# A four-layer graph network on one core: index lists copied two groups ahead, and five moves in the order of the work

## The diff under test

- GpSimd copies the window of index lists for the next four groups two groups before it needs it, and waits for that copy only when it gets there. The last groups of each loop are written out (`tail=2`).
- In layer 3 the scatter runs ten groups behind the fetch instead of eight.
- In layer 3 TensorE's row copy `rows3` stands first in a step, ahead of the projection.
- SyncE writes the geometry in 49 pieces, four groups behind the row dump, in place of ScalarE's one transfer. ScalarE issues the loads of the first two node tiles and of the short last tile at its start.
- In the sums of layer 2 the flags' loads stand six groups, the results' stores sixteen groups behind the row copies for the scatter.
- The weights' preparation on VectorE moves behind the first part of the first sort, and the short tile of the last 160 nodes into waits at the end of the sorts, with buffers of its own. Layer 0's scores start one node tile later (`SCORE_AT`).

```diff
-            def window(name, phase, into, tables, g, k, down=False):
+            def window(name, into, tables, g, down=False):
...
                 last.then_inc(S(name), 1)
-                hold(S(name), k + 1 + phase * WINDOWS)
+
+            def window_for(name, phase, used, tag, both, turn, tables, g, s, k, down=False):
+
+                if s == 0:
+                    if isinstance(g, int) and g == 0:
+                        window(name, both[turn], tables, g, down)
+                    hold(S(name), k + 1 + phase * WINDOWS)
+                if s == 2 and not (isinstance(g, int) and g + 2 >= NG):
+                    hold(used.sem(3), used.after(tag, 3, k))
+                    window(name, both[1 - turn], tables, g + 2, down)
...
-                         (put("l3", put_o, lambda s, c: wide[:, s, c, 0:F]), 8)], unroll=2 * UNROLL)
+                         (put("l3", put_o, lambda s, c: wide[:, s, c, 0:F]), 10)], unroll=2 * UNROLL, tail=2)
...
-            steps(pe, [(turn_sums("l3"), 5), (turn_msg("l3", "l3_unfanned"), 3), (project3, 1), (rows3, 0)])
+            steps(pe, [(rows3, 0), (turn_sums("l3"), 5), (turn_msg("l3", "l3_unfanned"), 3), (project3, 1)])
...
+            def dump_geo(g, s, k):
+
+                if isinstance(g, int) and g == 0:
+                    sp.wait_ge(S("geo_made"), 1)
+                here = bass.ds(g * GC, GC)
+                sp.dma_start(ex[:, here, 2 * F:EW], geo_o[:, here, :]).then_inc(S("geo_out"), 16)
+
+            steps(sp, [(dump, 0), (dump_geo, 4)], n=OC // GC)
...
-            steps(sp, [(put_rows, 0), (flags("l2", flag_row(cont_d[1]), "l2_scanned"), 0), (results("l2", 1), 10)])
+            steps(sp, [(put_rows, 0), (flags("l2", flag_row(cont_d[1]), "l2_scanned"), 6), (results("l2", 1), 16)])
...
+            for t in range(2):
+                base_in(t, t, 0)
+            act.dma_start(short_x, x[BT * P * BJ:, :].rearrange("(p j) f -> p j f", j=BL)).then_inc(S("short_in"), 16)
             act.wait_ge(S("squares"), 1)
             act.activation(len1[:, :, 0], len1[:, :, 1], ACT.Sqrt).then_inc(S("lengths"), 1)
-            act.wait_ge(S("geo_made"), 1)
-            act.dma_start(edge_x.rearrange("(p c) k -> p c k", c=OC)[:, :, 2 * F:EW], geo_o[:, :, :]).then_inc(S("geo_out"), 16)
...
-            act.wait_ge(S("weights_made"), 1)
-            for t in range(2):
-                base_in(t, t, 0)
-            act.dma_start(short_x[0:BR // BL, :], x[BT * P * BJ:, :].rearrange("(p j) f -> p (j f)", j=BL)).then_inc(S("short_in"), 16)
             beside = ahead()
```

More of the change, by code:

```diff
@@ L41 @@
 BL = 5
-BASE_USES = [len(range(t, BT + 1, 2)) for t in range(2)]
+BASE_USES = [len(range(t, BT, 2)) for t in range(2)]
 BASE1_LINKS, BASE2_LINKS = 13, 4
 COPY_P, COPY_J = 17, 120
-SCORE_AT, TILE_SCORES = 14, 2
+SCORE_AT, TILE_SCORES = 15, 2
 AHEAD = 8
@@ L195, in weave, with steps @@
                 running.remove(entry)
-def steps(eng, stages, n=NG, start=0, stop=None, unroll=UNROLL):
+def steps(eng, stages, n=NG, start=0, stop=None, unroll=UNROLL, tail=0):
     stages = [s if isinstance(s[0], tuple) else (s,) for s in stages]
@@ L207, in steps @@
     first = -(-(deep + 4) // unroll) * unroll
-    last = n // unroll * unroll
+    last = (n - tail) // unroll * unroll
     def step(t, at):
@@ L378, in build @@
         w3_d = zs_flat.rearrange("p (k m) -> p k m", k=16)
-        *base_f, bof, bmf, brf, short_x = carve(kept_g[:, :, :].rearrange("p c k -> p (c k)"),
-                                                (2 * BJ * F,) * 3 + (2 * BJ * 2 * F, 24 * BJ, 8 * BJ, BL * F))
+        *base_f, bof, bmf, brf, scf, sqf, sof, smf, srf = carve(kept_g[:, :, :].rearrange("p c k -> p (c k)"),
+                                                (2 * BJ * F,) * 3 + (2 * BJ * 2 * F, 24 * BJ, 8 * BJ, BL * F, BL * F, 2 * BL * F, 12 * BL, 4 * BL))
+        short_x, short_q = (t[0:BR // BL, :].rearrange("p (j f) -> p j f", f=F) for t in (scf, sqf))
+        short_o = sof[0:BR // BL, :].rearrange("p (q j f) -> p q j f", q=2, f=F)
+        short_s, short_r = (t[0:BR // BL, :].rearrange("p (t j) -> p t j", j=BL) for t in (smf, srf))
         bx, bc, bsq = (t.rearrange("p (s j f) -> p s j f", s=2, j=BJ) for t in base_f)
@@ L467, in dump @@
                 sp.dma_start(ex[:, bass.ds(g * GC, GC), 0:2 * F], row[:, s, :, 0:2 * F]).then_inc(rows_kept.sem(s), 16)
-            steps(sp, [(dump, 0)], n=OC // GC)
+            def dump_geo(g, s, k):
[4 more added lines that the diff above has]
+            steps(sp, [(dump, 0), (dump_geo, 4)], n=OC // GC)
             def flags(tag, table_row, used, down=False):
@@ L526, in _ @@
                 sp.wait_ge(S(f"base_out{b}"), 32 * BASE_USES[b])
+            sp.wait_ge(S("short_out"), 32)
             steps(sp, [(flags("l0", flag_row(cont_d[0]), "l0_scanned"), 0),
@@ L601, in load @@
                         hold(rows_kept.sem(s), rows_kept.after(tag, s, k))
-                    if s == 0:
-                        window("win", phases.index(tag), win[:, turn], [rows for _, rows, _ in sources], g, k, down)
+                    window_for("win", phases.index(tag), rows_in, tag, (win[:, 0], win[:, 1]), turn, [rows for _, rows, _ in sources], g, s, k, down)
                     slot = FEW - 1 - s if down else s
@@ L619, in store @@
                         hold(S(f"{tag}_done"), g + 1)
-                    if s == 0:
-                        window("win_put", layers.index(tag), win_p[:, turn].unsqueeze(1), [rows], g, k)
+                    window_for("win_put", layers.index(tag), rows_out, tag, (win_p[:, 0].unsqueeze(1), win_p[:, 1].unsqueeze(1)), turn, [rows], g, s, k)
                     for c in range(GC):
@@ L636, in fetch_x0 @@
                 hold(rows_kept.sem(s), rows_kept.after("x0", s, k))
-                if s == 0:
-                    window("win", 0, win[:, turn], (src_o, dst_o), g, k)
+                window_for("win", 0, rows_in, "x0", (win[:, 0], win[:, 1]), turn, (src_o, dst_o), g, s, k)
                 for j in range(2):
@@ L643, in fetch_x0 @@
                             .then_inc(rows_in.sem(s), 16)
-            steps(pool, [(fetch_x0, 0)], n=OC // GC, unroll=2 * UNROLL)
+            steps(pool, [(fetch_x0, 0)], n=OC // GC, unroll=2 * UNROLL, tail=2)
             pool.wait_ge(S("orders_made"), 1)
-            pool.wait_ge(S("geo_out"), 16)
+            pool.wait_ge(S("geo_out"), 16 * (OC // GC))
             def all_kept(tag):
@@ L653, in _ @@
             all_kept("x0")
-            steps(pool, [(fetch("l0", [(edge_x, edge_s[:, 0, :], 0)], ["l0_turned"]), 0)], unroll=2 * UNROLL)
+            steps(pool, [(fetch("l0", [(edge_x, edge_s[:, 0, :], 0)], ["l0_turned"]), 0)], unroll=2 * UNROLL, tail=2)
             pool.wait_ge(S("puts_made"), 1)
@@ L662, in _ @@
             pool.wait_ge(S("l0_turned"), NG)
-            steps(pool, [(fetch("geo", [(res_g, edge_s[:, 1, :], 0)], []), 0)], unroll=2 * UNROLL)
+            steps(pool, [(fetch("geo", [(res_g, edge_s[:, 1, :], 0)], []), 0)], unroll=2 * UNROLL, tail=2)
             all_kept("geo")
@@ L666, in _ @@
                 pool.wait_ge(S(f"base_out{b}"), 32 * BASE_USES[b])
+            pool.wait_ge(S("short_out"), 32)
             results_out("l0")
@@ L678, in rotate1 @@
                 last.then_inc(S("l1_rotated"), 1)
-            steps(pool, [(fetch("l1", [(states[0:U_D, :], kept_g[:, :, AT_1], 0), (states[0:U_D, :], get_d[:, :], F)], ["l1_coupled"]), 0), (rotate1, 1)], unroll=2 * UNROLL)
+            steps(pool, [(fetch("l1", [(states[0:U_D, :], kept_g[:, :, AT_1], 0), (states[0:U_D, :], get_d[:, :], F)], ["l1_coupled"]), 0), (rotate1, 1)], unroll=2 * UNROLL, tail=2)
             all_kept("l1")
             results_out("l1")
-            steps(pool, [(fetch("l2", [(states[0:U_D + EP, :], kept_g[:, :, AT_2], 0)], ["l2_products"], True), 0)], unroll=2 * UNROLL)
-            steps(pool, [(put("l0", put_a, lambda s, c: row[:, s, c, 0:F]), 0)], unroll=2 * UNROLL)
+            steps(pool, [(fetch("l2", [(states[0:U_D + EP, :], kept_g[:, :, AT_2], 0)], ["l2_products"], True), 0)], unroll=2 * UNROLL, tail=2)
+            steps(pool, [(put("l0", put_a, lambda s, c: row[:, s, c, 0:F]), 0)], unroll=2 * UNROLL, tail=2)
             settled("l0")
@@ L970, in hold @@
                 act.sem_inc(S("tick"), 1)
-            act.wait_ge(S("squares"), 1)
-            act.activation(len1[:, :, 0], len1[:, :, 1], ACT.Sqrt).then_inc(S("lengths"), 1)
-            act.wait_ge(S("geo_made"), 1)
-            act.dma_start(edge_x.rearrange("(p c) k -> p c k", c=OC)[:, :, 2 * F:EW], geo_o[:, :, :]).then_inc(S("geo_out"), 16)
-            def root(out_t, in_t, done):
-                act.activation(out_t, in_t, ACT.Sqrt).then_inc(done, 1)
+            x_base, s_base, o_base = (t[0:BT * P * BJ, :].rearrange("(t p j) f -> t p (j f)", p=P, j=BJ) for t in (x, states, out))
             def base_in(g, s, k):
@@ L984, in base_in, with root @@
```

(103 more changed lines are left out.)

## The program it belongs to

```python
x = _layernorm(x + _L0_gnn_ref(x, edge_index, ...))   # attention, softmax over the edges of a source
x = _layernorm(x + _L1_gnn_ref(x, edge_weight, edge_attr_3, edge_index, ...))  # equivariant message, radial MLP
x = _layernorm(x + _L2_gnn_ref(x, edge_index, ...))   # attention, softmax over the edges of a destination
x = _layernorm(x + _L3_gnn_ref(x, edge_attr_3, edge_index, ...))
# layer 3, per edge: msg = x[src][:, :, None] * Y[:, None, :]   (32 x 16 harmonics)
#                    agg = segment_sum(msg, dst); out = agg.reshape(n, -1) @ W + b
return x
```

## The kernel as it stood

| | |
|---|---|
| median of 3 runs | 2968.0 us (2960.31 to 2970.01) |
| the profiled execution | 2965.76 us, span 2963.4 us |
| TensorE busy | 1701.7 us (57%) |
| VectorE busy | 2095.7 us (71%) |
| ScalarE busy | 521.3 us (18%) |
| GpSimd busy | 2078.7 us (70%) |
| chain that ended last | VectorE 36%, issue 24%, GpSimd 18%, TensorE 12%, transfers 4% |

### One profiled run, no edit

The page is one execution under the profiler, slowest core; times in us unless marked ns, Lnnn a source line. Parts: engine busy times, 40 slices in busy tenths (PEclk is TensorE's granted clock), DMA queues, the critical chain, the costliest instruction groups (busy, mean ns, idle before and its releaser), DMA issues.

```text
span 2963.4 us, 35391 instructions
## 1 busy us (share of the span) xinstructions
PE 1701.7 (57%) x7305; PEld 1320.1 (45%) x7305; DVE 2095.7 (71%) x4139; ACT 521.3 (18%) x1857; POOL 2078.7 (70%) x2256
## 2 busy tenths in 40 slices
PE   0001101054425896689899985554599567777774
PEld 0000000044423554577777764443255356766663
DVE  7599978998787887699999995555653355555552
ACT  0001000133322221122222221000243301111111
POOL 7777777577764774777777764776577746677775
PEclk9999996555556656555555555555665578788876
DMA  8712221466641433111111111222122200000000
GB/s 63 77 38 60 43 63 23 104 156 156 146 100 42 93 87 92 20 25 27 29 28 27 27 27 30 39 37 39 24 48 47 51 11 13 17 18 16 17 18 10
DMA packets 408367, 147.23 MB, mean 50 GB/s; under 512 B 326006, under 2 KB 382217, under 8 KB 408296
## 3 DMA queue, kind: packets, MB, share of 16 engines
q1 hardware_dynamic: 301024, 63.98, 11.1%
q0 software_dynamic: 62720, 39.11, 8.3%
q10 hardware_dynamic: 44552, 43.40, 6.7%
HBM read 67.42 MB, written 66.20 MB: 45 GB/s over the span
## 4 chain that ended last, share of the span: by engine, by line
DVE 36%; issue 24%; POOL 18%; PE 12%; DMA 4%; ACT 2%; another core or an unknown queue 1%; DVEq 1%; SPq 1%; POOLq 0%; ACTq 0%
POOL row L609 13%; PE bank L956 8%; DVE late L1826 5%; POOL out L623 4%; DVE early L1466 4%; DVE early L1889 4%; DVE msg L1836 3%; DVE early L1467 3%; DVE msg L1833 1%; DMA row<-edge_x,win 1%; DVE early L1730 1%; PE bank L807 1%; DMA res_g<-idx_s 1%; DVE late L1816 1%
## 5 line engine op out<-in xcount | busy, mean ns | idle before, releaser
L609 POOL DMA_INDIRECT row<-states,win x784 | 746.5, 952 | 259.3 <-issue 220.3
L641 POOL DMA_INDIRECT row<-in_x,win x392 | 394.2, 1006 | 126.2 <-issue 115.5
L956 PE MATMUL bank<-late,zs 128*128 128x128 f32 x1568 | 278.5, 360 | 153.5 <-DVE msg L1899 143.8
L1730 DVE TENSOR_TENSOR_SCAN early<-flag,early,bank 32x512 f32<-32x512 f32 x192 | 241.2, 1256 | 151.1 <-DMA flag<-cont_d 67.8
L956 PEld LDWEIGHTS bank<-late,zs 128*128 128x128 f32 x1568 | 270.6, 273 | 165.8 <-issue 165.8
L1889 DVE TENSOR_TENSOR early<-bank,kept_g 128x2048 f32<-128x2048 f32 x49 | 112.3, 2291 | 249.8 <-PE bank L947 249.8
L739 PE MATMUL bank<-ident,early 128*128 128x128 f32 x116 | 38.5, 445 | 430.5 <-DVEq L1480 371.6
L609 POOL DMA_INDIRECT row<-edge_x,win x196 | 210.5, 1074 | 84.5 <-issue 50.6
L623 POOL DMA_INDIRECT out<-row,win_p x196 | 205.1, 1046 | 87.5 <-issue 57.2
L623 POOL DMA_INDIRECT out<-early,win_p x196 | 195.0, 995 | 92.2 <-issue 57.4
L609 POOL DMA_INDIRECT row<-res_g,win x196 | 208.4, 1063 | 66.3 <-issue 53.3
(11 more groups left out here) (372 smaller groups left out, 3786.7 us busy)
## 6 DMA issues: line engine op xcount, KB each, us to landing
flag<-cont_d SPq DMA_DIRECT2D x196, 64.0 KB
states<-early SPq DMA_DIRECT2D x49, 256.0 KB
row<-states,win POOLq DMA_INDIRECT x784
kept_g<-in_x ACTq DMA_DIRECT2D x39, 320.0 KB, 3.7
states<-kept_g ACTq DMA_DIRECT2D x39, 320.0 KB
out<-kept_g ACTq DMA_DIRECT2D x39, 320.0 KB
kept<-row SPq DMA_DIRECT2D x147, 64.0 KB
row<-in_x,win POOLq DMA_INDIRECT x392
```

The lines of the kernel that those rows point to most:

```text
L609: pool.indirect_dma_start(dest, None, tab, bass.IndirectOffsetOnAxis(win[:, turn, j, slot, c:c + 1], 0))\
L641: pool.indirect_dma_start(row[:, s, c, j * F:(j + 1) * F], None, x, bass.IndirectOffsetOnAxis(win[:, turn, j, s, c:c + 1], 0))\
L956: last = pe.matmul(psum[1 + s % 2][:, 0:P].rearrange("p (c e) -> p c e", c=GC), w3_d[:, q, :], v3[:, q, :, :], start=(q == 0), stop=(q == 15))
L1730: v.tensor_tensor_scan(agg[:, s, :], flag[:, s, :], bank(s)[0:F, :], 0.0 if first else agg[:, (s - 1) % FEW, GE - 1:GE], ALU.mult, ALU.add)\
```

## Measured

The edit saved 5.2% of the run time.

The kernel after takes 2813.3 us (median of 4 runs, 2809.13 to 2816.72) where the kernel before took 2964.4 us beside it: a ratio of 0.9481, 95% interval 0.947 to 0.9492. Its profiled execution took 2816.72 us, its span is 2814.5 us.

What follows compares the result with a forecast made beforehand. Sorting was taken to bound the time until the first layer, GpSimd three fetch stages and, after the change, the last layer. Gains of 42, 18, 22 and 58 us sum to 140 us, giving 2828 us, range 2785 to 2880.

Steps and rivals of the forecast that it cites:

- Start: Before the first layer, sorting is the path; ending VectorE's wait for the first node tile gains all of its 42 us.
- What held the first tile back: At the start, the first node tile's load is issued by ScalarE behind the one large geometry store: a 42.22 us wait.
- Index lists: Three fetch stages bound by GpSimd: each window copy's idle time shrinks by 0.5 us, twelve per stage, minus 18 us.
- Layer 2 with the scatter: Layer 2 with the first scatter: flags six behind free row copies queued behind flag loads during the softmax, minus 22 us.
- Last layer: Last layer: row copies first and scatters ten behind leave GpSimd bounding; filling keeps about 26 of 84 us idle, minus 58 us.
- The way to slower: Last layer: TensorE falls to the low clock, 15.5 us per group, layer 760 us, kernel 3053 us; slower given 0.03.

## Review

### Why the prediction was right and where it was wrong

The main cause of the measured 151 us (2964.4 to 2813.3) is the last layer, 85.7 us of 148.9 in the traces. There TensorE's row copy placed first and the scatters placed ten groups behind work only as a pair. On the kernel before, the row copy first alone took 3004.4 us against 2976.7 (slower), the longer lag alone 2972.9 us, both together 2911.0 us. The window copies two groups ahead add 17 us in this layer.

- **Total.** Foretold 2828 us in 2785 to 2880; measured 2813.3 us. The total held, and it held in part by luck, because misses in its terms went opposite ways.
- **Start, foretold 42 us, sorting being the path until layer 0 starts.** The unnamed queue was the load of the first node tile, as foretold: VectorE's wait is gone and the sorts end 40.3 us earlier. The step that the whole gain carries over failed. GpSimd's gather of the end points ends at 532 us with either kernel and becomes the path; GpSimd then waits 10.9 us for the last pieces of the geometry, so that layer 0's fetch starts 5.6 us later than before. What is won is a stop of GpSimd inside that fetch, 18.4 us for the first scores: 12.8 us net, not 42. The start of the first softmax still came 38.8 us earlier. Another 10.4 us are the rest of the fetch, which runs faster (windows copied ahead are worth 12 us up to the softmax). The last 15.6 us lie between the end of the fetch and the softmax, where the prediction took nothing to change: the short tile, which took VectorE from 858.2 to 864.8 us just before that softmax, is no longer in its way, and the scores stand one node tile later among the tiles. These two were not put back by themselves, so how the 15.6 us divide is open; with the loads behind the one store, or with the windows copied on the spot, they remain (14.7 and 14.4 us from the fetch to the softmax, 30.5 before).
- **What held the first tile back.** Foretold: its place behind the store. In the kernel before, issuing the first two loads behind the store held ScalarE for 57.06 us. But with one store again and the first tiles ahead of it, ScalarE still stood 43.33 us at issuing its next load, and VectorE's wait came back at 39.0 us. It is the store on ScalarE's queue, not the order of the first loads.
- **Index lists, foretold 18 us in three stages.** The mechanism was right, the size too small. A window's gap fell from 1.02 to 0.37 us, 0.65 and not 0.5 us; and with GpSimd now the path in the gather and in layer 3 as well, many more windows count than three times twelve. Put back alone they cost 56.6 us by medians, 44.1 us by spans.
- **Layer 2 with the scatter, foretold 22 us.** This term failed nearly whole: the stage fell by 5.0 us, and with the old order of the flags it takes the same 301.9 us. GpSimd's stop during the softmax (18.8 us before) did go, and the last scatter is issued 270.6 us after the first in place of 294.2. But GpSimd then stands 19.9 us waiting for layer 2's last results, since six groups of flags and sums come after the last rows. What was foretold as "some of it" was all of it in the traces.
- **Last layer, foretold 58 us, GpSimd being the next bound.** The bound was right: GpSimd is busy or issuing for nearly all of it. The 26 us that the filling was to keep did not remain: the waits other than issue come to 3.7 us. TensorE became faster too, which the sum had held fixed at 8.1 us a group. Its 32 matmuls of a projection took 5.44 us behind an idle 3.10 us before, 3.74 us when it ran on; over the layer they fell from 278.5 to 217.3 us busy. The 12.0 us from one spread to the next were one slow pair; the mean before was 11.04 us. The sum did not use them.
- **The way to slower, TensorE at the low clock.** It did not happen: the granted clock of the layer was 0.78 before and 0.81 after. The real danger was next to it and not seen: with the row copy first and the scatters left eight behind, the layer takes 615.8 us and the kernel is slower than before, with a granted clock of 0.74. There TensorE waits for a fetch, the fetch for an older scatter, and the scatter for rows that stand behind TensorE (GpSimd's waits for ScalarE's finished rows: 53.4 and 42.9 us; with the scatters ten behind, 0.6 us).

### What to carry to other kernels

When an engine runs its instructions in order, moving one with a wait to the front puts that wait ahead of everything behind it. Follow what the moved instruction now holds up round to the engine that feeds it, and widen the lag there in the same change. Before a gain in one stage is counted, find the engine that would bound it next: here GpSimd's gather bounded the start, and the last six groups of sums the scatter. A list that an engine copies for itself is cheap when it is copied a few groups ahead; the wait for the copy cost more than the copy.

### What the runs showed of the hardware that was not expected

- **A large store holds up the queue that issued it.** In the kernel after with the geometry in one store again (3724 KB in 152-byte rows on ScalarE's queue), that engine needed 43.33 us to issue one load of 320 KB, and stood still for it. In the Trainium skill, "DMA: Bandwidth & Descriptors", section "Queues, rings and completion order", ScalarE owns one ring on each transfer engine, whose descriptors are consumed in ring order. The trace agrees as far as it goes: the load behind the store waits, and GpSimd's indirect transfers go on (33 instructions from 64 to 106 us, against 36 in the kernel after).
- **The same store does not always land as fast.** It landed 67.8 us after its issue in the first profile of the kernel before and 80.2 to 82.4 us in five later profiles with that store, on three chips. With the old start the first tile was waited for 42.3 us in the first and 54.1 to 56.7 us in four of the others; the 12 us fit the difference between 2964 and 2977 us of the kernel before. What makes the store slower is not shown.
- **The place of TensorE's idle time decides which matmuls run at the low clock.** In the layer after, eight small matmuls took 1.75 us when the engine had idled 4.14 us shortly before, and 0.97 us when it had idled 0.67 us; the granted clock of these stretches was 0.50 and 1.00, the levels of 1.2 and 2.4 GHz. In the Trainium skill, "TensorE: Matmul & The Clock Gate", section "What's actually happening", the slow clock is the default and activity releases it. The rows agree: in the kernel before the idle time of 3.10 us stood right ahead of a projection, whose 32 matmuls took 5.44 us while the granted clock fell from 0.82 to 0.50; in the kernel after they took 3.74 us at 1.00. It is the place and not the amount: with the row copy put first and nothing else changed, TensorE idles 227 us of the layer, against 196 before, and the projections still fall from 278.5 to 227.1 us, without one matmul less.
- **An indirect transfer has a fixed price on GpSimd.** In the kernel after the means are 0.95 to 1.08 us for rows of 32 values, and 1.07 us for rows of 40 and of 102, with 0.30 us of issue behind each. So 392 transfers set a floor of about 500 us for the last layer (an estimate from its 383.28 us busy and 0.30 us for each).
